# Degree counts with 128 weights to a matmul, the table written in two-tile pieces through seven slots, and the sums zeroed by VectorE in the next stage

### Which function is being tuned?

```python
deg = segment_sum(ones_like(dst), dst, num_segments=n)
dinv = rsqrt(maximum(deg, 1e-30))
norm = dinv[src] * dinv[dst]
msg = XW[src] * norm[:, None]                        # one gathered row for each edge
z_local = segment_sum(msg, dst, num_segments=n) + b_gcn
# H = rows of layernorm(x), each divided by its length; XW = H @ W_gcn
```

### What was edited?

- The counting runs in eight parts of 32 groups instead of four of 64. The edge position within a group has eight places (seven used), so a matmul loads 16 x 8 = 128 weights instead of 16 x 7 = 112, and its output has 128 rows. Two sets of three PSUM banks alternate. Counts of 128 groups are added up at once (`select` runs twice, 128 weights each, read contiguously).
- The table is written in 49 pieces of two tiles through seven slots. ScalarE makes the first and second parts of each tile, VectorE the remainders and the third part; GpSimd takes no part. Five weight loads are issued between the pieces instead of before them.
- The space of the sums is zeroed by VectorE, one tile ahead of each step of the key stage.
- Some VectorE work (group-relative destinations) moves behind the one-hot vectors, the padding is set by VectorE at the start, and the range test has one more term.

```diff
-HK = WH * K
-CG = 64
-NQ = 4
-ECH = CG * K
+K8 = K + 1
+HK = WH * K8
+CG = 32
+NQ = 8
+ECH = CG * K8
 EP = NQ * ECH
-BANKS = (13, 13, 13, 13, 12)
+BANKS = (11, 11, 10)
 NBK = len(BANKS)
 NCA = 6
-T_ACT = 4
+UT = 2
+NU = NT // UT
+SLOTS = 7
+NRC = 3
...
+        X = cut(WH * K * P // 2).bitcast(BF16).rearrange("p (m g) -> p m g", g=P)
+        junk = cut(CH * D // 2).bitcast(BF16).rearrange("p (k d) -> p k d", k=CH)
         G_f = G[:, :, :].rearrange("p k f -> p (k f)")
-        ohd = [G_f[:, 0:NV * ECH].rearrange("p (v t) -> p v t", v=NV),
-               cut(NV * ECH // 2).bitcast(BF16).rearrange("p (v t) -> p v t", v=NV)]
+        ohd = G_f.rearrange("p (s v t) -> p s v t", s=2, v=NV)
         part_lo, part_hi = (G_f[:, 2 * ET * k:2 * ET * (k + 1)].bitcast(I32) for k in range(2))
-        oh_f = oh[:, :, :, :].rearrange("p s k w -> p (s k w)")
-        junk = [G_f[:, NV * ECH + k * D:NV * ECH + (k + 1) * D] for k in range(5)]
-        junk += [oh_f[:, k * D:(k + 1) * D] for k in range(CH - 5)]
         assert at[0] <= 9856
         at[0] = 5184
-        rc = cut(2 * CH * D, 2, CH, D)
+        rc = cut(NRC * UT * D, NRC, UT, D)
         zeros = arena[:, 0:CH * D].rearrange("p (k d) -> p k d", k=CH)
-        tb = G[:, :, :].rearrange("p (s k) f -> p s k f", s=2)
+        tb = G[:, :, :].rearrange("p (s k) f -> p s k f", s=SLOTS)
...
+            for u in range(NU):
+                if u == 8:
+                    sp.wait_ge(S["flag"], 1)
+                    sp.wait_ge(S["deg_t"], 1)
+                if u >= 8 and u % 4 == 0 and late:
+                    to, of = late.pop(0)
+                    sp.dma_start(to, of).then_inc(S["weights"], 16)
+                sp.wait_ge(S["t_lo"], u + 1)
+                sp.dma_start(table[u * UT * P:(u + 1) * UT * P, :].rearrange("(k p) f -> p k f", p=P),
+                             tb[:, u % SLOTS, :, :]).then_inc(t_out[u % SLOTS], 16)
...
-            pool.memset(zflat[:, NT * D:2 * ZN], 0.0).then_inc(S["zclear"], 1)
...
-            for c in range(NCH):
-                s = c % 2
-                if on_pool[c]:
-                    pool.wait_ge(S["t_mid"], c + 1)
-                    nc.gpsimd.tensor_tensor(tb[:, s, :, 2 * D:3 * D], rc[:, s, :, :], tb[:, s, :, D:2 * D],
-                                            ALU.subtract).then_inc(S[f"t_lo{s}"], 1)
-                pool.wait_ge(S["t_rc"], (c + 1) * CH)
-                pool.memset(xr[:, c * CH:(c + 1) * CH, :], 0.0).then_inc(S["zclear"], 1)
...
-            def counts_out(q):
-
-                wait(act, S["cnt"], q)
+            def counts_out(q_):
+
+                if q_ == NQ // 2:
+                    act.wait_ge(S["cnt"], 1)
+                g = q_ % (NQ // 2) * CG
                 for b in range(NBK):
-                    act.wait_ge(S["deg_ps"], q * NBK + b + 1)
-                    o_, n_ = sum(BANKS[0:b]) * HK, BANKS[b] * HK
-                    nc.scalar.activation(X[:, o_:o_ + n_], pb[b][0:LB * K, 0:n_], ACT.Copy).then_inc(S["deg_cp"], 1)
-
-            def t_scale(c):
-
-                s = c % 2
-                wait(act, S[f"t_out{s}"], c // 2 * 16)
-                for k in range(T_ACT):
-                    n = c * CH + k
-                    nc.scalar.activation(tb[:, s, k, 0:D], xr[:, n, :], ACT.Copy,
-                                         scale=c_[:, n:n + 1]).then_inc(S["t_ra"], 1)
-
-            def t_second(c):
-                s = c % 2
-                act.wait_ge(S["t_rc"], (c + 1) * CH)
-                nc.scalar.activation(tb[:, s, :, D:2 * D], rc[:, s, :, :], ACT.Copy).then_inc(S["t_mid"], 1)
+                    act.wait_ge(S["deg_ps"], q_ * NBK + b + 1)
+                    n_ = BANKS[b]
+                    nc.scalar.activation(
+                        X[:, :, g:g + n_].rearrange("p (j k) g -> p g j k", j=WH),
+                        pb[q_ % 2 * NBK + b][:, 0:n_ * HK].rearrange("p (g j k) -> p g j k", j=WH, k=K8)[:, :, :, 0:K],
+                        ACT.Copy).then_inc(S["deg_cp"], 1)
+                    g += n_
+
+            def t_scale(u):
+
+                slot = u % SLOTS
+                wait(act, t_out[slot], u // SLOTS * 16)
+                for k in range(UT):
+                    n_ = u * UT + k
+                    nc.scalar.activation(tb[:, slot, k, 0:D], xr[:, n_, :], ACT.Copy,
+                                         scale=c_[:, n_:n_ + 1]).then_inc(S["t_ra"], 1)
+
+            def t_second(u):
+                act.wait_ge(S["t_rc"], (u + 1) * UT)
+                nc.scalar.activation(tb[:, u % SLOTS, :, D:2 * D], rc[:, u % NRC, :, :],
+                                     ACT.Copy).then_inc(S["t_mid"], 1)
 
             act.preload_act_table_set("natural_log_exp_and_others")
-            for c in range(2):
+            sums(0)
+            sums(1)
+            for c in range(2, 4):
+                counts_out(2 * c - 4)
+                counts_out(2 * c - 3)
                 sums(c)
-            counts_out(0)
-            sums(2)
-            for q_ in range(1, NQ):
+            for q_ in range(4, NQ):
                 counts_out(q_)
-            for c in range(3, NCA):
+            for c in range(4, NCA):
...
+            t_scale(1)
+            for u in range(NU):
+                if u + 2 < NU:
+                    t_scale(u + 2)
+                t_second(u)
...
+            V.memset(lo_b, -1.0).then_inc(S["deg_pad"], 1)
+            V.memset(hi_b, -1.0).then_inc(S["deg_pad"], 1)
+            V.memset(row[:, 512:768], 0.0).then_inc(S["deg_pad"], 1)
+            V.memset(mp[:, :, 0:352], 0.0).then_inc(S["deg_pad"], 1)
+            dve.wait_ge(S["deg_pad"], 4)
...
+            def rest(u):
+                dve.wait_ge(S["t_ra"], (u + 1) * UT)
+                wait(dve, S["t_lo"], u - NRC + 1)
+                for k in range(UT):
+                    n_ = u * UT + k
+                    V.scalar_tensor_tensor(rc[:, u % NRC, k, :], xr[:, n_, :], c_[:, n_:n_ + 1], tb[:, u % SLOTS, k, 0:D],
                                            ALU.mult, ALU.subtract).then_inc(S["t_rc"], 1)
 
-            def third(c):
-                s = c % 2
-                dve.wait_ge(S["t_mid"], c + 1)
-                V.tensor_tensor(tb[:, s, :, 2 * D:3 * D], rc[:, s, :, :], tb[:, s, :, D:2 * D],
-                                ALU.subtract).then_inc(S[f"t_lo{s}"], 1)
-
-            hi(0)
+            def third(u):
+                dve.wait_ge(S["t_mid"], u + 1)
+                V.tensor_tensor(tb[:, u % SLOTS, :, 2 * D:3 * D], rc[:, u % NRC, :, :], tb[:, u % SLOTS, :, D:2 * D],
+                                ALU.subtract).then_inc(S["t_lo"], 1)
...
+            for u in range(NU):
+                third(u)
+                if u + 2 < NU:
+                    rest(u + 2)
+            dve.wait_ge(S["t_lo"], NU)
...
+            def clear_sums(i):
+
+                n_ = min(P, ZN - i * P) if isinstance(i, int) else P
+                V.tensor_copy(zT[:, :, ds(i * P, n_)], zero_t[:, :, 0:n_]).then_inc(S["zclear"], 1)
+
             def fast():
                 clear()
                 dve_onehot(dve, 0, 0)
+                V.memset(zero_t, 0.0).then_inc(S["xpad"], 1)
+                dve.wait_ge(S["xpad"], 2)
+                clear_sums(0)
 
                 def kv(i, it, s):
                     dve_onehot(dve, i + 1, 1 - s)
+                    clear_sums(i + 1)
                     pad_kv(i)
                     dve_kv(dve, i, s)
+                    dve.wait_ge(S["zclear"], i + 2)
                     dve_group_add(dve, i, s)
...
             def count(q_):
                 pe.wait_ge(S["deg_oh"], (q_ + 1) * NV)
-                onehot = ohd[q_ % 2].rearrange("p v t -> p (v t)")
+                onehot = ohd[:, q_ % 2, :, :].rearrange("p v t -> p (v t)")
                 g = 0
                 for b in range(NBK):
-                    if q_:
-                        pe.wait_ge(S["deg_cp"], (q_ - 1) * NBK + b + 1)
+                    if q_ >= 2:
+                        pe.wait_ge(S["deg_cp"], (q_ - 2) * NBK + b + 1)
                     for j in range(BANKS[b]):
-                        last = T.matmul(pb[b][0:LB * K, j * HK:(j + 1) * HK], onehot[:, g:LB * ECH:CG],
+                        last = T.matmul(pb[q_ % 2 * NBK + b][:, j * HK:(j + 1) * HK], onehot[:, g:LB * ECH:CG],
                                         onehot[:, LB * ECH + g:NV * ECH:CG], start=True, stop=True)
                         g += 1
                     last.then_inc(S["deg_ps"], 1)
 
-            def select(q_):
-                pe.wait_ge(S["deg_cp"], (q_ + 1) * NBK)
-                to, at_ = pb[5][CG * (q_ % 2):CG * (q_ % 2 + 1), :], q_ // 2 * (LB * WH)
+            def select(h):
+                pe.wait_ge(S["deg_cp"], (h + 1) * NQ // 2 * NBK)
                 for j in range(WH):
                     for k in range(K):
-                        last = T.matmul(to[:, at_ + j * LB:at_ + (j + 1) * LB], X[:, j * K + k:CG * HK:HK],
```

(137 more changed lines are left out.)

### What did one profiled run look like?

How to read it: one execution, slowest core, us unless ns; L and a number is a source line. 1 busy time by engine, 2 the same in 40 slices (tenths; PEclk the granted TensorE clock), 3 DMA queues, 4 the chain that set the end, 5 groups by cost and what they waited for, 6 DMA issues and landing times.

```text
span 2535.2 us, 54415 instructions
## 1 busy us (share of the span) xinstructions
PE 1987.2 (78%) x16790; PEld 1432.5 (57%) x16790; DVE 1342.5 (53%) x4500; ACT 930.3 (37%) x2439; POOL 1660.7 (66%) x1695
## 2 busy tenths in 40 slices
PE   6500488888888887886898889888988888889887
PEld 6400355555555555554666666666666666666665
DVE  6565644444444444443655656565655655565555
ACT  4523333333334343431333333333333333333323
POOL 0033577777777777774677777777777777777760
PEclk9999998998999898997999999999999999999989
DMA  7133565656656565664556656566666656565650
GB/s 235 33 128 112 169 172 165 174 165 171 172 164 170 166 170 164 170 169 118 156 163 174 173 165 173 168 173 168 177 172 170 174 166 173 164 174 165 172 154 13
DMA packets 214492, 403.99 MB, mean 159 GB/s; under 512 B 67731, under 2 KB 134334, under 8 KB 214446
## 3 DMA queue, kind: packets, MB, share of 16 engines
q0 software_dynamic: 106304, 326.67, 45.7%
q1 hardware_dynamic: 108142, 76.77, 10.2%
HBM read 371.23 MB, written 32.07 MB: 159 GB/s over the span
## 4 chain that ended last, share of the span: by engine, by line
POOL 51%; issue 23%; PE 11%; DMA 6%; DVE 5%; ACT 2%; POOLq 1%; DVEq 0%; SPq 0%; ACTq 0%
POOL G L239 51%; DMA table<-G 3%; PE bank L1668 2%; PE bank L627 2%; DMA G<-table,idx 2%; PE bank L258 1%; PE bank L495 1%; POOL G L1047 1%; ACT G L1130 1%; ACT G L1136 1%; PE bank L778 1%; PE bank L1678 1%; DMA idx<-in_src_t 1%; DVE G L1456 1%; PE bank L488 1%
## 5 line engine op out<-in xcount | busy, mean ns | idle before, releaser
L239 POOL DMA_INDIRECT G<-table,idx x1661 | 1609.7, 969 | 580.8 <-issue 530.3
L258 PE MATMUL bank<-oh,G 128*128 128x64 bf16 x9966 | 378.6, 203 | 296.2 <-DMA G<-table,idx 263.6
L258 PEld LDWEIGHTS bank<-oh,G 128*128 128x128 bf16 x9966 | 351.9, 105 | 352.4 <-DMA G<-table,idx 186.9
L323 PE MATMUL bank<-wkv,arena 128*128 128x512 f32 x784 | 390.0, 644 | 0.0
L627 PE MATMUL bank<-arena,w 128*128 128x256 f32 x1176 | 313.1, 422 | 0.0
L627 PEld LDWEIGHTS bank<-arena,w 128*128 128x128 f32 x1176 | 247.2, 215 | 65.3 <-issue 27.4
L349 DVE TENSOR_REDUCE arena<-arena 128x16 f32<-128x1024 f32 x98 | 119.5, 1219 | 295.2 <-ACT arena L334 295.2
L636 ACT ACTIVATE arena<-bank,hb 128x256 f32<-128x256 f32 x294 | 123.2, 470 | 371.6 <-PE bank L627 370.9
L323 PEld LDWEIGHTS bank<-wkv,arena 128*128 128x128 f32 x784 | 160.5, 217 | 162.9 <-issue 162.9
L495 PE MATMUL bank<-mp,arena 128*128 128x512 f32 x392 | 189.9, 608 | 0.0
L1047 POOL TENSOR_TENSOR G<-arena,G 128x1792 bf16<-128x1792 f32 x7 | 27.0, 3855 | 218.7 <-ACT G L1136 218.7
(11 more groups left out here) (245 smaller groups left out, 2934.0 us busy)
## 6 DMA issues: line engine op xcount, KB each, us to landing
G<-table,idx POOLq DMA_INDIRECT x1661
arena<-in_x SPq DMA_DIRECT2D x194, 128.0 KB, 3.1
table<-G SPq DMA_DIRECT2D x14, 1344.0 KB, 5.1
out_rows<-arena SPq DMA_DIRECT2D x97, 128.0 KB
zT<-in_x SPq DMA_DIRECT2D x13, 896.0 KB, 11.4
idx<-in_src_t SPq DMA_DIRECT2D x237, 3.5 KB
wkv<-in_w_kvT SPq DMA_DIRECT2D x1, 1024.0 KB, 5.0
arena<-in_dst_t SPq DMA_DIRECT2D x1, 830.5 KB, 4.7
```

Of the source, the lines that this page charges most:

```text
L239: pool.indirect_dma_start(G[:, s * K + j, :], None, table, bass.IndirectOffsetOnAxis(ap=idx[:, s, j:j + 1], axis=0)).then_inc(S[f"gat{s}"] ...
L258: last = nc.tensor.matmul(AGG[s][:, c, :], G[:, s * K + j, o_:o_ + P], oh[:, s, j, :], start=(j == 0 and part == 0 and c == 0), stop=(j == ...
L323: last = nc.tensor.matmul(pb[bank][:, :], ttk[:, s, c, :], wkv[:, c, half * INNER:(half + 1) * INNER], start=(c == 0), stop=(c == 1))
```

### What were the times without the change?

| | us |
|---|---|
| median of three runs | 2537.52 (2535.26 to 2540.26) |
| profiled execution | 2536.96 |
| its span | 2535.2 |
| busy: TensorE matmuls | 1987.2 (78%) |
| busy: TensorE weight loads | 1432.5 (57%) |
| busy: GpSimd | 1660.7 (66%) |
| busy: VectorE | 1342.5 (53%) |
| busy: ScalarE | 930.3 (37%) |
| last table write begins | 271.65 |
| first gather begins | 278.18 |

### What was expected?

GpSimd's gathers were taken to bound the kernel, so savings before the first gather reach the end: 2537.5 - 30 (counting) - 78 (table) + 3 (clears) = 2432 us, range 2412 to 2458 us.

### What happened to the run time?

New time over old: 0.9628, so faster.

| | before | after |
|---|---|---|
| median, us | 2536.65 (2535.26 to 2540.26) | 2444.34 (2436.04 to 2446.11) |
| ratio, 95% interval | | 0.9628 (0.9602 to 0.9653) |
| span of the profiled execution | 2535.2 | 2443.9 |
| first window operation (all degree counts added up) | 97.3 | 82.0 |
| scale of the nodes known, table begins | 119.5 | 103.8 |

Both medians are of four runs; the 2537.52 us further up is that of the first three of the kernel before. From the span down, the rows are read from one profiled execution of each kernel.

What follows compares the result with a forecast made beforehand.

Steps and rivals of the forecast that it cites:

- The sum: Whole kernel: 2537.5 less 30 for counting, less 78 for table, plus 3 for clears, gives 2432 us.
- the 12 us that the prediction named for strided loads as slow as before: Counting: strided loads staying at 1.8 ns a column take 59 us; earlier start and fewer selections leave about 12 us.
- A microsecond before the first gather is a microsecond at the end: Whole kernel: GpSimd's 1661 gathers of 0.97 us set the pace, so time saved before them moves the end one for one.
- The table term: Table stage: seven slots and small pieces overlap engines and writes; 49 pieces at 1.55 us, 80 us with fill, saving 78.
- GpSimd no longer works beside VectorE, so the 0.41 us should hold: Table stage: VectorE's 2 x 0.41 + 0.6 = 1.4 us per two-tile piece counts on GpSimd's absence.
- The counting term: Counting: 128-weight loads at the contiguous 105 ns cost about 27 us instead of 51, selections halve; 30 us taken off.
- VectorE's own list then limits it: Counting: once weight loads are fast, VectorE's work sets the pace, so 30 us come off.
- The clears, 3 us: Key stage: 98 VectorE clears of some 0.25 us, outside the gathers' chain with VectorE about half idle, charged 3 us.
- the strongest way to end slower: Gathers: VectorE's clears hold up each group by over a microsecond; 98 x 1.2 us = 118 us would give 2550 us.

### Why was the prediction right in direction and mostly in size?

**Main cause.** The kernel became 92 us faster chiefly because table writes no longer stand in series with the computing: the table stage went from 157.8 to 76.5 us. Before, a serial loop through two buffers of seven tiles (scale, second part, third part, then a write of 5.1 us) took 11.3 us a chunk on average. With the change's seven slots cut to four and nothing else changed, the stage took 118.5 us and the kernel 2484.72 us (one run) in place of 2444.34. With GpSimd alone taken out of the stage of the kernel before, and the two large buffers kept, it took 150.1 us and the kernel 2532.74 us, against 2542.58 for the kernel before in runs made beside it. So the 81.3 us go in three steps: 7.7 (157.8 to 150.1) for taking GpSimd out, 31.6 (to 118.5) for four slots of two tiles in place of two of seven, with all scaling on ScalarE and five weight loads among the pieces, and 42.0 (to 76.5) for the three further slots. Two-tile pieces through only two slots were not run, so the 31.6 us are not divided between small pieces and more slots.

**The sum: 2432 us forecast, 2444.34 measured.** The counting fell 14.3 us short of its 30, and the gather stretch cost 5.5 us where 3 had been charged; the table brought 3.3 us more than its 78, which hid part of this. About 1 us is in the starting figure and in medians against profiled executions. The 15.7 us of the counting lie near the 12 us that the prediction named for strided loads as slow as before, but that is chance: the loads were fast.

**A microsecond before the first gather is a microsecond at the end: held, within 5.5 us.** The first gather moved from 278.2 to 181.4 us, 96.8 us; the span fell by 91.3 us. The stretch from the last gather to the end is 75.5 us in both.

**The table term, a stage of 158 us down to 80 because slots and small pieces let the engines and the writes overlap, saving 78: held.** It measured 157.8 to 76.5 us, saving 81.3. VectorE sets the pace at 1.39 us for a piece of two tiles, where 1.55 had been reckoned. Scaling waited for a table write only once, for 2.1 us; that write took 6.29 us where most take 2.4, and a 1 MB load of weights had been issued just ahead of it on the same queue.

**"GpSimd no longer works beside VectorE, so the 0.41 us should hold": right, but the reason only in part.** The 0.41 us are what VectorE needs for one tile's remainder; in the change two take 0.79 us. The timeline of the kernel before shows what GpSimd did to the remainders (start us, us, engine, line, operation, tiles, count):

```profile
124.95 6.18 DVE L1450 SCALAR_TENSOR_TENSOR arena<-zT,c,G 128x256 f32<-128x256 f32 x7
...
125.88 3.79 POOL L1047 TENSOR_TENSOR G<-arena,G 128x1792 bf16<-128x1792 f32 x1 [122.77 <-ACT G L1136]
...
141.13 2.86 DVE L1450 SCALAR_TENSOR_TENSOR arena<-zT,c,G 128x256 f32<-128x256 f32 x7
```

The seven remainders took 2.86 us alone and 6.18 us beside GpSimd's 3.79 us tensor operation. Beside GpSimd's memsets they did not slow at all: with 14 memsets of 1.59 us put back among them, a remainder's mean duration was 479 ns, where the change has 474 (each overlaps the next), and the kernel took 2442.47 us, the same as the change within noise. The Trainium skill (SBUF — State Buffer, "SBUF: two separate sides") says that a VectorE operation with two SBUF inputs contends only against a GpSimd operation that reads SBUF. These runs agree: the tensor operation reads SBUF, the memset does not.

**The counting term, 30 us: mis-sized; it measured 15.7.** The forecast was that loads of 128 strided weights would run about as fast as contiguous ones, and that VectorE's work would then set the pace of the counting. The step that failed was the second, "VectorE's own list then limits it". The weight loads did speed up as forecast: 256 of them in 21.6 us, 32 matmuls in 2.7 us, where 64 had taken 12.9. With 112 weights at the very same stride, and counts copied contiguously, 32 took 6.2 us, so the full 128 make the load fast. The granted clock was 1.00 in all of these stretches. The Trainium skill (TensorE: Matmul & The Clock Gate, "Weight-path perf modes — Fast Weight Load (FWL) and DoubleRow") says that fast weight load is on when the number of weights is 128 and the type is not FP32, and that it may be strided; the trace agrees. But ScalarE, which I left out of the sum, had become the limit: the change copies counts out of PSUM in a transposed order, so that a row is written with 256 bytes from one element to the next. A copy of 128x385 took 2148 ns, and 24 of them, with the row sums between, are the chain from 26 to 80 us. With only the order of the copy made contiguous, it took 498 ns, the table began at 89.7 us instead of 119.5 (29.8 us off), and the kernel took 2426.65 us. There, VectorE's work is the chain from 43.7 us on, as forecast. So the 30 us were there, and the strided copy hid half of them. It hid nearly all that 128 weights bring: with 112 weights and a contiguous copy the table began at 105.8 us and the kernel took 2446.13 us, about the time of the change. So a counting with neither the fast loads nor the transposed copy gains 13.7 us, nearly the 15.7 of the change. What these come from is not shown piece by piece; the traces show an earlier start (first matmul at 20.1 instead of 24.6 us in the change) and two selections in place of four, and the counting in two sets of banks is a third candidate.

**The clears, 3 us, and the strongest way to end slower.** The prediction charged 3 us for 98 clears of the sums, now on VectorE beside the gathers, and named as the strongest way to end slower that each would hold up a group of gathers by over a microsecond. That did not happen. The stretch from first to last gather grew by 5.5 us, but it is 2186.6 us with the clears back on GpSimd, and 2181.4 us (as before the change: 2181.5) in the kernel with the contiguous copy, which has the clears on VectorE. Over seven traces it lies between 2181 and 2189 us on no pattern of the clears. Nor do the 5.5 us arise at one place. Against the kernel before, and counted from the first gather of each, the change is 4.6 us behind at its 333rd gather, 0.9 at its 997th and 5.5 at the last. At the 665th gather, near the end of the stage with the clears, the kernel with the contiguous copy is 1.2 us ahead of the kernel before, and the one that clears on GpSimd 3.7 behind. What makes the gathers drift by such amounts is open, and so no run shows that the clears cost anything.

### What carries over to other kernels?

A buffer loop through a slow write is worth laying out as a chain. Where the write's wait stood in it, here, more slots of smaller pieces brought 73.6 us and taking the slow engine out brought 7.7; the gain ends when one engine works without pause. When an operation is made cheap by a new layout, price the operations that now have to produce that layout: here the transposed copy on ScalarE ate nearly all that the fast weight loads gave. And where a list of work stands behind the operation that is sped up or slowed, count the whole list in.

### What did the runs show of the hardware?

- ScalarE's copy from PSUM to SBUF as bf16, 128x385: 498 ns written contiguously, 2148 ns (1.67 us from one to the next) written with 256 bytes between elements.
- Weight loads of bf16 in the matmuls of the counting and the selections, from one matmul to the next, at a granted clock of 1.00: 112 weights 0.20 us at a stride of 128 bytes (64 in 12.9 us) and 0.19 us at 64 bytes (32 in 6.2 us); 128 weights 0.083 us at 64 bytes (32 loads in 2.66 us), 0.059 us at 70 bytes (35 in 2.07 us) and 0.037 us contiguous (35 in 1.29 us). So the fast load works strided, but slower: 1.6 times the contiguous time at 70 bytes, with 16 columns streamed in both, and 2.2 times at 64 bytes, where 40 columns are streamed, so that not all of it need be the stride.
- VectorE's operation with two SBUF inputs, seven in 2.86 us, took 6.18 us beside a GpSimd tensor operation and did not slow beside a GpSimd memset.
